# Two expert layers: TensorE's block programs rolled into loops of four blocks, with other buffer counts

**Trace summary.** The page is one execution under the profiler, slowest core; times in us unless marked ns, Lnnn a source line. Parts: engine busy times, 40 slices in busy tenths (PEclk is TensorE's granted clock), DMA queues, the critical chain, the costliest instruction groups (busy, mean ns, idle before and its releaser), DMA issues. The chain is left out here.

```text
span 3124.5 us, 44372 instructions
## 1 busy us (share of the span) xinstructions
PE 2793.3 (89%) x14293; PEld 1747.8 (56%) x14320; DVE 1637.9 (52%) x4050; ACT 1511.5 (48%) x3080; POOL 1581.9 (51%) x1609
## 2 busy tenths in 40 slices
PE   6796996996759889766989999999999999999999
PEld 4565995775723333336974444444444444777776
DVE  4436444655349999974325555555555555211112
ACT  3431333332657777632225666666666664433333
POOL 0011774423739999943435555555555554699100
PEclk9898998887979999998989999999999999999999
DMA  5001676101122222233000000000000000000000
GB/s 174 0 24 64 205 205 166 55 5 38 49 68 77 78 76 74 79 102 139 23 12 1 1 0 0 0 0 0 0 0 0 0 0 8 20 8 8 14 7 28
DMA packets 90998, 141.34 MB, mean 45 GB/s; under 512 B 12315, under 2 KB 48038, under 8 KB 90838
## 3 DMA queue, kind: packets, MB, share of 16 engines
q1 hardware_dynamic: 80726, 118.93, 12.4%
q0 software_dynamic: 9728, 19.94, 2.8%
q10 hardware_dynamic: 384, 0.46, 0.1%
HBM read 122.71 MB, written 24.97 MB: 47 GB/s over the span
## 5 line engine op out<-in xcount | busy, mean ns | idle before, releaser
L1791 POOL TENSOR_TENSOR l3a_p<-l3a_p,l3a_rden 128x512 f32<-128x512 f32 x512 | 521.6, 1040 | 482.0 <-DVE l3a_rden L1827 479.3
L1817 DVE CUSTOM_DVE_ANT_0 l3a_p<-bank,relative_bias 128x512 f32<-128x512 f32 x512 | 333.4, 689 | 213.5 <-PE bank L1966 206.6
L1887 ACT ACTIVATE l3a_p<-l3a_p,l3a_low 128x512 f32<-128x512 f32 x512 | 365.4, 719 | 4.5 <-DVE l3a_low L1817 4.5
L1975 PEld LDWEIGHTS bank<-ident,l3a_p 128*128 128x128 f32 x2048 | 228.4, 140 | 162.7 <-issue 158.1
L2708 POOL TENSOR_TENSOR l2a_dBu<-l2a_du,l2a_bs 128x1024 f32<-128x1024 f32 x128 | 299.1, 2349 | 33.7 <-DVE l2a_h L2932 32.3
L1893 ACT COPY l3a_pT<-bank 128x512 f32<-128x512 f32 x256 | 150.2, 587 | 324.2 <-PE bank L1975 323.8
L2932 DVE TENSOR_TENSOR_SCAN l2a_h<-bank,l2a_dBu 128x1024 f32<-128x1024 f32 x128 | 290.3, 2279 | 8.7 <-ACT bank L2839 8.7
L1560 ACT ACTIVATE l3f_h<-bank,l3f_b 128x512 f32<-128x512 f32 x256 | 175.1, 687 | 244.7 <-PE bank L1668 241.4
L1966 PE MATMUL bank<-l3a_kT,l3a_qT 64*128 64x512 f32 x1024 | 291.0, 644 | 1.4 <-DVE l3a_low L1817 0.7
L1975 PE MATMUL bank<-ident,l3a_p 128*128 128x128 f32 x2048 | 273.6, 276 | 0.6 <-ACT l3a_pT L1893 0.5
L1677 PEld LDWEIGHTS bank<-l3f_w,l3f_h 128*128 128x128 f32 x2048 | 237.6, 192 | 27.3 <-issue 27.3
(11 more groups left out here) (516 smaller groups left out, 4889.2 us busy)
## 6 DMA issues: line engine op xcount, KB each, us to landing
l2a_bs<-l2a_b_rows SPq DMA_DIRECT2D x128, 256.0 KB, 3.3
l0fe_wi<-in_L_ffn_in_dram SPq DMA_DIRECT2D x40, 516.0 KB
l0fe_wo<-in_L_ffn_out_dram SPq DMA_DIRECT2D x40, 320.0 KB, 3.4
by_place<-by_distance SPq DMA_DIRECT2D x16, 512.0 KB, 15.2
relative_bias<-by_place SPq DMA_DIRECT2D x16, 448.0 KB, 11.2
l0fe_answers<-l0f_y_rows SPq DMA_DIRECT2D x16, 256.0 KB, 5.0
l3f_w<-in_L_ffn_W_dram SPq DMA_DIRECT2D x16, 256.0 KB, 3.1
switch_out<-in_L_ffn_out_dram SPq DMA_DIRECT2D x1, 2560.0 KB, 14.5
```

The lines of the kernel that those rows point to most:

```text
L1791: ins = pool.tensor_tensor(a, a, rden[:, t, h:h + 1].to_broadcast([P, S]), ALU.mult)
L1817: bk.drain(dve.tensor_tensor_reduce(p[u % 2][h][:, t, :], ps(job)[:], bias[:, u % HP * 2 + h, b0:b0 + S], 1.0, 3.0e38, ALU.add, ALU.min, l ...
L1887: ins = act.activation(a, a, ACT.Exp, bias=low[h][:, t:t + 1], scale=-1.0, accum_out=den[:, t, h:h + 1])
L1975: ins = pe.transpose(ps(job)[:, t * P:(t + 1) * P], p[u % 2][h][:, t, kt * P:(kt + 1) * P], chip.ident[:])
```

**Starting point.**

- time of the profiled execution: 3126.31 us, its span 3124.5 us
- PE, DVE, ACT, POOL busy over the span: 89%, 52%, 48%, 51%
- layer 0's blocks: matmuls of L1008 start at 294.9 to 512.5 us
- PE busy in 350 to 390 us (layer 0): 40.00 of 40 us, granted clock 1.00
- layer 0's indirect DMAs on POOL: 1022 ns median for a fetch, idle before them 77.2 us in 77 cases ("issue"), rows in SBUF 3.5 us after issue (2.8 to 6.1)
- layer 0's matmuls: hidden 146.6 us, answers 77.8 us, turning 14.9 us
- layer 1's blocks: first fetch starts at 757.8 us, last send at 866.4 us
- PE busy in 790 to 830 us (layer 1): 30.72 of 40 us, granted clock 1.00
- idle of PE before the first matmul group of a turn in layer 7's loop (L1938): 11.5 us in all, 6.5 of it "issue"

**Computes.**

```python
# layer 0, experts: top 2 of 8, width 512
v = _selected_matmul(xb, wv, sv, one_hot)              # (x @ wv[e]) * sv[e]
y = jax.nn.gelu(_selected_matmul(xb, w, s, one_hot))
out = _selected_matmul(v * y, w1, s1, one_hot)
out = jnp.sum(expert_gate.reshape(B, S, K, 1) * out.reshape(B, S, K, Dm), axis=2)
...
# layer 1, experts: top 1 of 8, width 512
h1 = jnp.maximum(jnp.einsum('th,ehf->etf', xt, W1) + b1[:, None, :], 0.0)
ye = jnp.einsum('etf,efh->eth', h1, W2) + b2[:, None, :]
y = jnp.einsum('te,eth->th', onehot, ye) * gate[:, None]
```

**Modification.** TensorE's programs of both layers become: the first four blocks written out, an engine loop over the groups of four blocks between, and the last four written out. Waits inside the loop compare with a value worked out from the loop's counter. The buffer counts become multiples that the loop can name: layer 0 goes from NW, NX, NY = 3, 6, 3 to 4, 4, 3 and layer 1 from 3, 8, 4 to 4, 4, 4. The order of TensorE's steps stays. The other engines' programs stay written out and follow NW and NX only.

```diff
--- before.py
+++ after.py
@@ -854,7 +854,9 @@
     Q = GB // P
     NB = blocks_of(top, GB)
     NIN, NOUT = w_in.shape[2], w_out.shape[2]
-    NW, NX, NY = 3, 6, 3
+    NW, NX, NY = 4, 4, 3
+    TURN = 4
+    assert NB % TURN == 0 and TURN == NW == NX
     PAIRS = J // 2
     with ExitStack() as ctx:
         sb = lambda name, shape, dt=F32: chip.sb(ctx, f"{L}e_{name}", shape, dt)
@@ -988,46 +990,56 @@
 
             @block.tensor
             def _(pe):
-                def turn_rows(b):
-                    pe.wait_ge(fetched[b % NX], (b // NX + 1) * (16 * Q))
-                    if b >= 2:
-                        pe.wait_ge(xT_ready, b - 1)
+                def turn_rows(turn, u):
+                    k, of = u % TURN, turn + u // TURN
+                    pe.wait_ge(fetched[k], (of + 1) * (16 * Q))
+                    if not (isinstance(turn, int) and turn * TURN + u < 2):
+                        pe.wait_ge(xT_ready, turn * TURN + (u - 1))
                     for q in range(Q):
-                        ins = pe.transpose(xT_bank[b % 2][:, q * P:(q + 1) * P], xs[b % NX][:, q, :], chip.ident[:])
+                        ins = pe.transpose(xT_bank[u % 2][:, q * P:(q + 1) * P], xs[k][:, q, :], chip.ident[:])
                     ins.then_inc(xT_turned, 1)
 
-                def hidden(b):
-                    pe.wait_ge(weights_in[b % NW], (b // NW + 1) * 16)
-                    pe.wait_ge(xT_ready, b + 1)
+                def hidden(turn, u):
+                    first = isinstance(turn, int) and turn * TURN + u == 0
+                    pe.wait_ge(weights_in[u], (turn + 1) * 16)
+                    pe.wait_ge(xT_ready, turn * TURN + (u + 1))
                     for jj in range(PAIRS):
                         for k in range(1 + glu):
                             bank, summed, ready = ((h_bank, h_summed, g_ready), (v_bank, v_summed, h_ready))[k]
-                            if b:
-                                pe.wait_ge(ready, (b - 1) * PAIRS + jj + 1)
+                            if not first:
+                                pe.wait_ge(ready, turn * (TURN * PAIRS) + ((u - 1) * PAIRS + jj + 1))
                             for j in (2 * jj, 2 * jj + 1):
-                                ins = pe.matmul(cols(bank[jj], j), wi[b % NW][:, k * F + j * P:k * F + (j + 1) * P], xT[b % 2][:],
-                                                start=True, stop=True)
+                                ins = pe.matmul(cols(bank[jj], j), wi[u][:, k * F + j * P:k * F + (j + 1) * P], xT[u % 2][:], start=True, stop=True)
                             ins.then_inc(summed, 1)
 
-                def answer(b):
-                    pe.wait_ge(weights_out[b % NW], (b // NW + 1) * 16)
-                    pe.wait_ge(hidden_ready, (b + 1) * PAIRS)
-                    if b >= 2:
-                        pe.wait_ge(y_ready, b - 1)
+                def answer(turn, u):
+                    k, of = u % TURN, turn + u // TURN
+                    pe.wait_ge(weights_out[k], (of + 1) * 16)
+                    pe.wait_ge(hidden_ready, turn * (TURN * PAIRS) + (u + 1) * PAIRS)
+                    if not (isinstance(turn, int) and turn * TURN + u < 2):
+                        pe.wait_ge(y_ready, turn * TURN + (u - 1))
                     for q in range(Q):
                         for j in range(J):
-                            ins = pe.matmul(y_bank[b % 2][:, q * D:(q + 1) * D], h[b % 2][:, j, q * P:(q + 1) * P],
-                                            wo[b % NW][:, j * D:(j + 1) * D], start=(j == 0), stop=(j == J - 1))
+                            ins = pe.matmul(y_bank[u % 2][:, q * D:(q + 1) * D], h[u % 2][:, j, q * P:(q + 1) * P],
+                                            wo[k][:, j * D:(j + 1) * D], start=(j == 0), stop=(j == J - 1))
                     ins.then_inc(y_summed, 1)
 
-                turn_rows(0)
-                for b in range(NB):
-                    hidden(b)
-                    if b + 1 < NB:
-                        turn_rows(b + 1)
-                    if b:
-                        answer(b - 1)
-                answer(NB - 1)
+                def blocks(turn):
+                    for u in range(TURN):
+                        hidden(turn, u)
+                        if not (turn_is_last(turn) and u == TURN - 1):
+                            turn_rows(turn, u + 1)
+                        if not (turn_is_first(turn) and u == 0):
+                            answer(turn, u - 1)
+
+                turn_is_first = lambda turn: isinstance(turn, int) and turn == 0
+                turn_is_last = lambda turn: isinstance(turn, int) and turn == NB // TURN - 1
+                turn_rows(0, 0)
+                blocks(0)
+                with pe.Fori(1, NB // TURN - 1) as turn:
+                    blocks(turn)
+                blocks(NB // TURN - 1)
+                answer(NB // TURN - 1, TURN - 1)
 
 
 def top2_glu_experts(chip, w):
@@ -1063,7 +1075,9 @@
 
     nc = chip.nc
     NB = blocks_of(1, P)
-    NW, NX, NY = 3, 8, 4
+    NW, NX, NY = 4, 4, 4
+    TURN = 4
+    assert NB % TURN == 0 and TURN == NW == NX
     with ExitStack() as ctx:
         sb = lambda name, shape, dt=F32: chip.sb(ctx, f"{L}e_{name}", shape, dt)
         each = lambda n, name, shape: [sb(f"{name}{u}", shape) for u in range(n)]
...
@@ -1179,38 +1193,48 @@
 
             @block.tensor
             def _(pe):
-                def turn_rows(b):
-                    pe.wait_ge(fetched[b % NX], (b // NX + 1) * 16)
-                    if b >= 2:
-                        pe.wait_ge(xT_ready, b - 1)
-                    pe.transpose(xT_bank[b % 2][:, 0:P], xs[b % NX][:], chip.ident[:]).then_inc(xT_turned, 1)
-
-                def hidden(b):
-                    pe.wait_ge(weights_in, b + 1)
-                    pe.wait_ge(xT_ready, b + 1)
-                    if b >= 2:
-                        pe.wait_ge(h_ready, b - 1)
+                def turn_rows(turn, u):
+                    k, of = u % TURN, turn + u // TURN
+                    pe.wait_ge(fetched[k], (of + 1) * 16)
+                    if not (isinstance(turn, int) and turn * TURN + u < 2):
+                        pe.wait_ge(xT_ready, turn * TURN + (u - 1))
+                    pe.transpose(xT_bank[u % 2][:, 0:P], xs[k][:], chip.ident[:]).then_inc(xT_turned, 1)
+
+                def hidden(turn, u):
+                    pe.wait_ge(weights_in, turn * TURN + (u + 1))
+                    pe.wait_ge(xT_ready, turn * TURN + (u + 1))
+                    if not (isinstance(turn, int) and turn * TURN + u < 2):
+                        pe.wait_ge(h_ready, turn * TURN + (u - 1))
                     for j in range(J):
-                        ins = pe.matmul(h_bank[b % 2][:, j * P:(j + 1) * P], wi[b % NW][:, j * P:(j + 1) * P], xT[b % 2][:], start=True, stop=True)
+                        ins = pe.matmul(h_bank[u % 2][:, j * P:(j + 1) * P], wi[u][:, j * P:(j + 1) * P], xT[u % 2][:], start=True, stop=True)
                     ins.then_inc(h_summed, 1)
 
-                def answer(b):
-                    pe.wait_ge(weights_out, b + 1)
-                    pe.wait_ge(h_ready, b + 1)
-                    if b >= 2:
-                        pe.wait_ge(y_ready, b - 1)
+                def answer(turn, u):
+                    k = u % TURN
+                    pe.wait_ge(weights_out, turn * TURN + (u + 1))
+                    pe.wait_ge(h_ready, turn * TURN + (u + 1))
+                    if not (isinstance(turn, int) and turn * TURN + u < 2):
+                        pe.wait_ge(y_ready, turn * TURN + (u - 1))
                     for j in range(J):
-                        ins = pe.matmul(y_bank[b % 2][:, 0:D], h[b % 2][:, j, :], wo[b % NW][:, j * D:(j + 1) * D], start=(j == 0), stop=(j == J - 1))
+                        ins = pe.matmul(y_bank[u % 2][:, 0:D], h[u % 2][:, j, :], wo[k][:, j * D:(j + 1) * D], start=(j == 0), stop=(j == J - 1))
                     ins.then_inc(y_summed, 1)
 
-                turn_rows(0)
-                for b in range(NB):
-                    if b + 1 < NB:
-                        turn_rows(b + 1)
-                    hidden(b)
-                    if b:
-                        answer(b - 1)
-                answer(NB - 1)
+                def blocks(turn):
+                    for u in range(TURN):
+                        if not (turn_is_last(turn) and u == TURN - 1):
+                            turn_rows(turn, u + 1)
+                        hidden(turn, u)
+                        if not (turn_is_first(turn) and u == 0):
+                            answer(turn, u - 1)
+
+                turn_is_first = lambda turn: isinstance(turn, int) and turn == 0
+                turn_is_last = lambda turn: isinstance(turn, int) and turn == NB // TURN - 1
+                turn_rows(0, 0)
+                blocks(0)
+                with pe.Fori(1, NB // TURN - 1) as turn:
+                    blocks(turn)
+                blocks(NB // TURN - 1)
```

(1 more changed line is left out.)

**Effect.** Slower: a run takes 3.2% more time than it did.

The changed kernel takes 3220.57 us (median of 8 runs, 3209.79 to 3224.64) against 3120.53 us before (8 runs): the ratio is 1.0316, 95% interval 1.0299 to 1.0332. It is 3.2% slower, outside the predicted range. The profiled execution took 3214.07 us with a span of 3212.3 us.

A forecast was written before the change was run, and what follows sets the result against it. The prediction took layer 1 as bound by GpSimd and layer 0 by TensorE; 28 us and 3 us in layer 1 plus 6 us in layer 0 made 37 us, so 3159 us, range 3138 to 3185 us.

The forecast's parts named there:

- The main cause, foreseen: Both layers: with four row buffers fetch(b+4) is issued behind send(b), which waits for answer b; 28 us in layer 1.
- a loss of 37 us: Whole kernel: 28 us and 3 us in layer 1 plus 6 us in layer 0, giving 3159 us.
- the circle in layer 1 as 6.9 us for two blocks: Layer 1: answer b to answer b+2 takes 6.9 us, 3.45 us a block against 2.7 us, adding 28 us over 36 blocks.
- The handing over: Layer 1: from the end of an answer to the start of the next send, taken as 0.75 us.
- 2.7 us a block: Layer 1 before the change: GpSimd's send and fetch with their idle gaps cost 2.7 us for each block.
- 2.1 us of matmuls at full speed: Layer 1: TensorE's part of the 6.9 us, from turning the rows to the end of the answer, 2.1 us.
- 6 us for layer 0: Layer 0, bound by TensorE: occasional late landings and eight jumps back together cost 6 us.
- the circle there at 10.5 us: Layer 0: four indirect DMAs and a 3.5 us landing take about 10.5 us for two blocks, against 11.2 us of matmuls.
- 3 us for the loops' waits: Layer 1: the loop's register waits lie in the same chain of send, fetch and answer and add 3 us.
- jumps back: Layer 0: eight loop jumps at up to 0.9 us each show on a full TensorE, within the 6 us.
- the fourth weight buffer brings nothing: Layer 0: a fourth weight buffer gains nothing, since TensorE doesn't wait for weights there.
- The rival that I named, GpSimd's backlog hiding the landing: Layer 1: queued sends hide the landing; with shorter code in layer 0, 3118 us; chances 0.07 faster, 0.08 no change.

**Why the prediction gave the right cause and too small a loss.**

**The main cause, foreseen.** Fetching four blocks ahead in place of eight and six is what cost the time. GpSimd issues everything in one order: send(b), the answers of block b, then fetch(b+4), the rows of block b+4. So fetch(b+4) stands behind send(b), which waits for the answer of block b, while TensorE turns block b+4 before it makes answer b+2. So a send, a fetch with its landing and a block's matmuls follow each other with nothing beside them, once for two blocks. With the row buffers alone cut to four, no loop anywhere, the kernel took 3207.0 us; with the loops kept and eight row buffers 3118.83 us, against 3121 us before; with the loops and four buffers kept but the fetch issued ahead of the send 3129.24 us. The changed kernel takes 3220.57 us. The Trainium skill, "DMA: Bandwidth & Descriptors", section "Rules for kernel authors", says to issue a DMA early and wait on it late; the traces agree, with TensorE's waits for rows in layer 1 at 68.5 us after and 20.6 us before. I predicted a loss of 37 us, the measured one is 100 us, and the terms of the sum failed as follows.

**First failed step: the circle in layer 1 as 6.9 us for two blocks, adding 28 us.** At full clock it measured 7.54 and 7.87 us, in the run with one extra matmul a block, where first to last send gives 3.87 us a block. In the turn of 7.54 us the send (1.38 us until the fetch), the landing (2.62 us) and TensorE's part (2.22 us) are close to what I had read from the trace of before. The handing over is not: I took 0.75 us from the end of the answer to the start of the next send, and it is 1.32 us. GpSimd starts 0.90 us after a drain that it really waits for. The 0.3 us that I took is its gap in a full queue, and layer 1 before has nothing else. But layer 0 of the same trace has true waits, and shows the longer time. VectorE's timeline and GpSimd's there, in the kernel before:

```profile
307.45 0.42 DVE L957 TENSOR_TENSOR l0fe_y<-bank,l0fe_wo 128x256 f32<-128x256 f32 x1 [0.79 <-PE bank L1019]
...
312.91 0.42 DVE L957 TENSOR_TENSOR l0fe_y<-bank,l0fe_wo 128x256 f32<-128x256 f32 x1 [0.79 <-PE bank L1019]
```

```profile
308.80 1.03 POOL L914 DMA_INDIRECT l0f_y_rows<-l0fe_y,l0f_target  x1 [5.32 <-DVE l0fe_y L957]
```

The first drain ends at 307.87 us, and the send that waited 5.32 us for it starts 0.93 us later. So this term could have been read before the change. The base was wrong too: I counted 2.7 us a block before, but first to last send was 97.5 us over 39 steps, 2.5 us each, since eight of the 40 fetches were already done when the sends began. Together (3.87 - 2.50) x 39 = 53 us, not 28 (and 36 times the 0.75 us that I had is 27).

**Second failed step: nothing was allowed for TensorE's clock.** My sum took 2.1 us of matmuls at full speed. The traces show a granted clock of 0.76 to 0.87 over most of layer 1 after the change, where it was 1.00 before, and eight matmuls at 1.91 and 1.98 us for 1.06 us. Around many of the circle's waits, of 2 to 3 us, the clock fell from 2.4 to 1.2 GHz, and every slow matmul lengthens the circle in which it stands: the mean is 8.7 us for two blocks, against 7.7 us at full clock. With one or two useless matmuls of 512 columns added a block the clock stayed at 0.96 to 1.00 past the start of the layer, and layer 1 took 159.7 and 158.1 us in place of 176.7 us: the clock is some 17 to 19 us of the loss. The Trainium skill, "TensorE: Matmul & The Clock Gate", section "HAM oscillation — how this bites in real kernels", describes a kernel that waits for a DMA at each tile and starts each tile slow again. This trace agrees in part, with 0.76 in 810 to 850 us: not every pair starts slow, and behind the wait of 3.43 us that ended at 845.74 us the next eight matmuls took 1.13 us.

**Third: 6 us for layer 0, measured 16 us.** I set the circle there at 10.5 us against 11.2 us of matmuls, a margin of 0.7 us with a landing of 3.5 us, its median. There was no such margin. TensorE needs less: in the rows of before shown above the drains follow each other by 5.46 us, 10.9 us for two blocks, as the 11.2 us add up matmuls whose records overlap. And the circle needs more, because the handing over is too short here as well. In the stall at 375.21 us the landing was 5.4 us, and from the drain before the send (364.94 us) to the drain two blocks on (378.01 us) it took 13.07 us; with a landing of 3.5 us the same turn would come to 11.2 us, by my estimate. So the circle only just fits or misses at its median, and with landings spread from 2.8 to 6.1 us (before) TensorE waited ten times inside the layer, 12.4 us in all, where it never waited before. With eight or five row buffers, or with the fetch ahead of the send, layer 0 is back at 217.6 to 217.9 us.

**Fourth: 3 us for the loops' waits and a part of layer 0's 6 us for jumps back.** With eight row buffers the looped kernel has a ratio of 0.9991 (0.9978 to 1.0004) to before, and with the fetch ahead of the send, where the loops turn eight times as in the changed kernel, TensorE is busy 40.00 of 40 us in layer 0. The right term was none. My price of a jump, up to 0.9 us, was a misreading: I spread 6.5 us of idle time in layer 7 over seven jumps, but it is a single wait, ahead of that layer's first matmul (us in all, times, longest):

```profile
PE bank L1938 <- issue: 6.5, 1, 6.5
```

That the fourth weight buffer brings nothing agrees with the run with eight row buffers.

The rival that I named, GpSimd's backlog hiding the landing, would have needed a queue of waiting sends. Four buffers drain it: GpSimd was idle 64.0 us for answers.

**What stays open.** The steps above add up to the 88 us between the two traces, not to the 100 us between the medians. With the buffers cut and no loops the median was 3207.0 us, with the loops 3220.57 us. The two expert layers differ by under 2 us between the two traces, and 8.6 us of the difference lie in the layer between them, whose code is the same. In the eight traces of this case that stretch took 239.0 to 249.8 us, at a granted clock of 0.82 in the two shortest and 0.78 in the longest, so one trace of each kernel can't tell such a difference from the spread of executions. The loops with eight buffers, and with four buffers and the fetch ahead of the send, show no such cost. What makes the medians differ I have not tested.

**What to carry to other kernels.**

Before cutting a prefetch distance, look for what the fetch stands behind in its engine's order, and walk the circle from one answer to the answer that needs its fetch. Read the handing over where the engine truly waits, in another layer if need be. The circle's time divided by the blocks it spans must stay under the pace of the bound engine, with the longest landings in it and not the median. Where it doesn't, try the order of issue first: here it brought back nearly all that buffers would. Once a circle binds, TensorE idles in it, and the price of its clock can come on top, 17 to 19 us here.

**What the runs showed of the hardware.**

- GpSimd started an indirect DMA 0.90 us after the drain it waited for, against 0.30 us from the end of its previous DMA when nothing was awaited (layer 1 after). In layer 0 of the kernel before it was 0.93 us at the send of 308.80 us.
- TensorE's loops over four or eight blocks, with waits against values of the loop counter, cost nothing measurable even where TensorE is busy all the time: a ratio of 0.9991 (0.9978 to 1.0004) with loops over eight blocks, and 217.9 us for layer 0 with loops over four and the fetch ahead of the send, against 217.6 us before.
- Extra matmuls with no use made the kernel 27 to 30 us faster by the medians (3193.97 and 3190.32 against 3220.57 us), of which the traces show 17 and 19 us in the layer where they stand, and 6 and 11 us in the stretch between the expert layers, which has none of them.
